# Four graph layers in one kernel: reordering the seam between layer 1 and layer 2

**Trace summary.** One profiled execution on the slowest core, in us unless ns is written; L12 is line 12 of the kernel. 1 busy time (PEld: TensorE's weight loads), 2 busy tenths in 40 slices (PEclk: granted clock), 3 DMA queues, 4 the chain that ended last, 5 costly groups with the idle time before them and its releaser, 6 DMA issues.

```text
span 278.2 us, 5285 instructions; the slowest of 8 cores (273.0 to 278.2 us)
## 1 busy us (share of the span) xinstructions
PE 251.5 (90%) x2007; PEld 137.0 (49%) x2007; DVE 234.7 (84%) x447; ACT 213.3 (77%) x320; POOL 142.6 (51%) x102
## 2 busy tenths in 40 slices
PE   3999999999977889989999999999996797989785
PEld 3552222242244679757677777777772121222223
DVE  4279999999988597679998899999759999999753
ACT  3369888869856898876899888888667999889711
POOL 5000333110041300169999999999201799879920
PEclk9999999999997999999999999999999589598799
DMA  5998000000000200004420000000000000000001
GB/s 141 263 326 276 6 2 1 0 2 0 2 1 0 75 2 1 4 0 151 152 78 0 2 2 2 0 4 4 2 0 0 0 2 0 0 2 1 0 2 75
DMA packets 3913, 11.02 MB, mean 40 GB/s; under 512 B 688, under 2 KB 944, under 8 KB 3888
## 3 DMA queue, kind: packets, MB, share of 16 engines
q1 hardware_dynamic: 3600, 10.16, 11.3%
q10 hardware_dynamic: 288, 0.53, 0.8%
HBM read 10.16 MB, written 0.52 MB: 38 GB/s over the span
## 4 chain that ended last, share of the span: by engine, by line
PE 63%; DVE 18%; POOL 6%; ACT 6%; issue 4%; DMA 1%; DVEq 0%; ACTq 0%
PE psum L526 12%; PE acc L809 7%; PE psum L787 6%; POOL tiles L512 6%; PE acc L665 6%; PE acc L962 6%; PE psum L639 4%; PE psum L772 3%; PE acc L772 3%; PE psum L649 2%; PE psum L600 2%; ACT tiles L1264 2%; DVE ring L1485 2%; DVE tC L1495 1%; PE psum L910 1%
## 5 line engine op out<-in xcount | busy, mean ns | idle before, releaser
L512 POOL TENSOR_TENSOR tiles<-tiles,edge 128x1024 f32<-128x1024 f32 x20 | 47.2, 2401 | 20.4 <-ACT tiles L1265 20.4
L461 POOL TENSOR_TENSOR xs<-xs,tC 128x512 f32<-128x512 f32 x9 | 11.6, 1288 | 64.2 <-DVE tC L1495 64.2
L962 PE MATMUL acc<-tiles,v 128*32 128x512 f32 x128 | 36.5, 736 | 2.9 <-POOL tiles L512 2.9
L1681 DVE CUSTOM_DVE_ANT_0 ring<-psum,maskB 128x1024 f32<-128x1024 f32 x32 | 38.9, 1217 | 0.0
L1070 ACT ACTIVATE ring<-psum 128x1024 f32<-128x1024 f32 x32 | 31.2, 1021 | 8.7 <-PE psum L649 7.4
L476 POOL TENSOR_SCALAR maskB<-v 128x1024 bf16<-128x1024 int32 x8 | 28.9, 3635 | 15.3 <-DVE hn L1358 8.1
L1167 ACT ACTIVATE ring<-ring,small 128x1024 f32<-128x1024 f32 x32 | 36.6, 1145 | 0.2 <-DVE small L1681 0.2
L526 PE MATMUL psum<-ident,ring 128*128 128x128 f32 x256 | 33.6, 274 | 0.0
L526 PEld LDWEIGHTS psum<-ident,ring 128*128 128x128 f32 x256 | 29.4, 140 | 5.6 <-issue 1.9
L1827 DVE SCALAR_TENSOR_TENSOR ring<-psum,vn,edge 128x1024 f32<-128x1024 f32 x24 | 29.0, 1276 | 0.8 <-PE acc L962 0.7
L962 PE MATMUL acc<-ring,v 128*32 128x512 f32 x96 | 27.5, 747 | 0.8 <-DVE hT L1827 0.8
(11 more groups left out here) (302 smaller groups left out, 652.6 us busy)
## 6 DMA issues: line engine op xcount, KB each, us to landing
edge<-in_adjT SPq DMA_DIRECT2D x8, 512.0 KB, 11.2
v<-in_adj SPq DMA_DIRECT2D x8, 512.0 KB, 3.5
xin<-in_x SPq DMA_DIRECT2D x2, 256.0 KB, 3.5
rows<-in_rows ACTq DMA_DIRECT2D x1, 512.0 KB, 7.8
out<-xs SPq DMA_DIRECT2D x2, 256.0 KB, 2.0
wT<-in_matrices SPq DMA_DIRECT2D x1, 320.0 KB, 12.4
wT<-in_matrices SPq DMA_DIRECT2D x1, 256.0 KB, 4.5
w<-in_L_gnn_W SPq DMA_DIRECT2D x2, 64.0 KB, 12.2
```

What stands on the lines that cost most here:

```text
L512: pool.tensor_tensor(tile, tile, edge[:, n % T, :], ALU.mult).then_inc(S["p3_pool"], 1)
L962: last = mm(sums3[32 * h:32 * h + 32, i * HALF:(i + 1) * HALF], v3[:, c, 4 * g + h, :], tile3(n, h)[:, i * HALF:(i + 1) * HALF], start=Fal ...
L1681: v.tensor_tensor_reduce(out=ring[:, w % RING, :], in0=slot[1 - w % 2], in1=maskB[:, w // H0, :], scale=-SCALE, scalar=-FLOOR, op0=ALU.add ...
```

**Old kernel.**

- median of 3 runs: 278.66 us (278.57 to 279.76)
- the profiled execution, time: 280.02 us
- its span on the slowest core: 278.2 us (all cores 273.0 to 278.2)
- TensorE (PE) busy: 251.5 us, 90%
- VectorE (DVE) busy: 234.7 us, 84%
- ScalarE (ACT) busy: 213.3 us, 77%
- GpSimd (POOL) busy: 142.6 us, 51%
- the chain that ended last: PE 63%, DVE 18%, POOL 6%, ACT 6%, issue 4%

**Reference program.**

```python
h = jnp.maximum(_layernorm(x, axis=-1), 0.0)
x = x + _L1_gnn_ref(h, adj, W, a)            # 8 x 1024 x 128
#   Wh = h @ W;  e = leaky_relu(e_src + e_dst^T), masked by adj
#   elu(softmax(e) @ Wh)
h = jnp.maximum(_layernorm(x, axis=-1), 0.0)
x = x + _L2_gnn_ref(h, adj, wq, bq, wk, bk, wv, bv, wo, bo)
#   q, k, v: 4 heads of 32;  scores masked by adj, softmax, times v, times wo
h = jnp.maximum(_layernorm(x, axis=-1), 0.0)
x = x + _L3_gnn_ref(h, adj, adj[None], ...)  # e + softplus(beta) * log(adj + 1e-6), 8 heads of 16
```

**Modification.** In layer 1, six of the eight tiles get the sums of two blocks of the second half right behind those of the first half. The first half's inverse deviation goes from GpSimd to ScalarE. The lower part of the queries is taken behind the second half's normalisation instead of ahead of it. The stacks get two PSUM places and one counter each for keys and for queries, and their order changes. One more of the edge tiles (three instead of two) is prepared inside layer 2's loop, with a distance of 7 units instead of 8.

```diff
-EDGES_LATE = range(6, T)
+EDGES_LATE = range(5, T)
+SUMS_AHEAD = 6
...
             if i == 0:
-                return slot[(2 + 2 * h + of_q) % 3][:, 0:HALF]
-            return (slot[2][:, HALF:N], acc[:, 0, :], slot[2][:, 0:HALF], acc[:, 1, :])[(2 * h + of_q) % 4]
+                return ((slot[2][:, 0:HALF], acc[:, 1, :]), (slot[0][:, 0:HALF], slot[1][:, 0:HALF]))[of_q][h % 2]
+            return ((slot[2][:, HALF:N], slot[2][:, 0:HALF]), (acc[:, 0, :], acc[:, 1, :]))[of_q][h % 2]
...
                 if c == 1:
-                    inverse_deviation(slice(0, T // 2), VAR_2)
                     pool.wait_ge(S["h_ready"], 6)
...
+                h_transposed(2, 0, slot[2])
+                projected(0)
+                pe.wait_ge(S["n1_ready"], NH)
+                values_of(0)
+                stack(0, 0, 0)
+                stack(0, 1, 0)
+                h_transposed(2, 1, slot[2])
+                stack(0, 0, 1)
+                stack(0, 1, 1)
+                projected(1)
                 stack_heads(0, range(2, H0))
                 stack_heads(1, range(0, 2))
...
-                for i in range(2):
-                    for c in range(T):
-                        if i == 0:
-                            pe.wait_ge(S["z1_ready"], 1)
-                            pe.wait_ge(S["v1_ready"], c + 1)
-                            pe.wait_ge(S["p1_ready"], c + 1)
-                        for t in range(T // 2):
...
+                for c in range(T):
+                    pe.wait_ge(S["z1_ready"], 1)
+                    pe.wait_ge(S["v1_ready"], c + 1)
+                    pe.wait_ge(S["p1_ready"], c + 1)
+                    last = sums(0, c, range(T // 2))
+                    if c < SUMS_AHEAD:
+                        sums(1, c, range(0, 2))
+                last.then_inc(S["n1_psum"], 1)
+                for c in range(SUMS_AHEAD, T):
+                    sums(1, c, range(0, 2))
+                for c in range(T):
+                    last = sums(1, c, range(2, T // 2))
+                last.then_inc(S["n1_psum"], 1)
...
                 exponential(0)
                 edge_powers(range(EDGES_EARLY, EDGES_LATE[0] - 1))
+                inverse_deviation(slice(0, T // 2), VAR_2)
                 edge_logarithm(EDGES_LATE[0] - 1)
...
                     for at, c in enumerate(EDGES_LATE):
-                        if w == 8 * at + 5:
+                        if w == 7 * at + 5:
                             edge_logarithm(c)
-                        if w == 8 * at + 9:
+                        if w == 7 * at + 9:
                             edge_power(c)
...
                     if i == 1:
-                        lower_parts(0)
-                    norm_apply(i, hx, xs, ("isd_pool", "isd_ready")[i]).then_inc(S["h_ready"], 1)
+                        lower_parts(0, range(0, 1))
+                    norm_apply(i, hx, xs).then_inc(S["h_ready"], 1)
+                lower_parts(0, range(1, 2))
...
-            stacked_queries(0, range(0, 1))
             values2(0)
-            stacked_queries(0, range(1, 2))
+            stacked_queries(0, range(0, 2))
             lower_parts(1)
```

More of the change, by code:

```diff
@@ L127 @@
     "dve_link act_link pool_link "
-    "k_psum q_psum k0_ready q0_ready k_hi q_hi k_split q_split stack_psum k_stacked q_stacked "
+    "k_psum q_psum k0_ready q0_ready k_hi q_hi k_split q_split kstack_psum qstack_psum k_stacked q_stacked "
     "eps_set var_ready isd_ready isd_pool h_ready hT_psum hT_ready v_psum v_ready "
@@ L565, in project_values @@
                 last.then_inc(S["v_psum"], 1)
-            def stack_heads(i, heads=range(H0)):
[L570 to L589, removed]
@@ new lines, in stack @@
+            def stack(i, h, of_q):
+                cs = slice(i * HALF, (i + 1) * HALF)
+                picked, shift = ((pick_k, 1), (pick_q, 2))[of_q]
+                flat = picked[:, h, :, :].rearrange("p r f -> p (r f)")
+                parts = (k_parts, q_parts)[of_q]
+                stacked_by, done = (("k_stacked", "kstack_psum"), ("q_stacked", "qstack_psum"))[of_q]
+                if h == 0:
+                    pe.wait_ge(S["q_split" if of_q else "k_split"], i + 1)
+                if h >= 2:
+                    pe.wait_ge(S[stacked_by], stacked(i, h - 2))
+                if i == 1 and h == 0 and of_q:
+                    pe.wait_ge(S["v_ready"], 2)
+                if i == 1 and h == 1:
+                    pe.wait_ge(S["k_stacked"], stacked(0, H0 - 1 if of_q else H0 - 2))
+                dst = stack_at(i, h, of_q)
+                mm(dst, flat[:, shift * DH0:shift * DH0 + P], parts[:, 0, cs], start=True, stop=False)
+                mm(dst, flat[:, 0:P], parts[:, 1, cs], start=False, stop=True).then_inc(S[done], 1)
@@ L591, in first_projections @@
+            def stack_heads(i, heads=range(H0)):
+                for h in heads:
+                    stack(i, h, 0)
+                    stack(i, h, 1)
             def first_projections():
@@ L603, in queries_keys, with projected @@
             def queries_keys():
[L605 to L608, removed]
+                def projected(i):
                     project_T(2, slot[0], wT[:, 4 + WK, :], i).then_inc(S["k_psum"], 1)
                     project_T(2, slot[1], wT[:, 4 + WQ, :], i).then_inc(S["q_psum"], 1)
-                    if i == 0:
-                        pe.wait_ge(S["n1_ready"], NH)
-                        values_of(0)
-                        stack_heads(0, range(0, 1))
+                h_transposed(2, 0, slot[2])
[8 more added lines that the diff above has]
+                projected(1)
                 stack_heads(0, range(2, H0))
@@ L761, in layer1, with sums @@
                 keep_clock(acc[:, 0, 0:P], WARM1)
-                for i in range(2):
-                    for c in range(T):
-                        if i == 0:
-                            pe.wait_ge(S["z1_ready"], 1)
-                            pe.wait_ge(S["v1_ready"], c + 1)
-                            pe.wait_ge(S["p1_ready"], c + 1)
-                        for t in range(T // 2):
[L771 to L774, removed]
+                def sums(i, c, ts):
+                    for t in ts:
+                        q = (i * T // 2 + t) * P
+                        last = mm(sums1[i][:, t, 0:P + 1], tiles1[c][:, q:q + P], v1[:, c, 0:P + 1],
+                                  start=(c == 0 and t % 2 == 0), stop=(c == T - 1 and t % 2 == 1))
+                    return last
+                for c in range(T):
[11 more added lines that the diff above has]
+                last.then_inc(S["n1_psum"], 1)
             def layer2():
@@ L1049, in stacked_keys @@
                 for h in heads:
-                    act.wait_ge(S["stack_psum"], 2 * stacked(i, h) - 1)
+                    act.wait_ge(S["kstack_psum"], stacked(i, h))
                     go(ks[:, h, cs], stack_at(i, h, 0), ACT.Copy).then_inc(S["k_stacked"], 1)
@@ L1379, in queries0, with lower_parts @@
                 v.tensor_scalar(q0T[:, cs], first_at(i, 1), cols[:, 0:1], None, ALU.add).then_inc(S["q0_ready"], 1)
-            def lower_parts(i):
+            def lower_parts(i, of=range(2)):
                 cs = slice(i * HALF, (i + 1) * HALF)
                 for parts, src, col, hi, done in ((k_parts, slot[0], 3, "k_hi", "k_split"),
-                                                  (q_parts, slot[1], 2, "q_hi", "q_split")):
+                                                  (q_parts, slot[1], 2, "q_hi", "q_split"))[of[0]:of[-1] + 1]:
                     v.wait_ge(S[hi], i + 1)
@@ L1394, in stacked_queries @@
                 for h in heads:
-                    v.wait_ge(S["stack_psum"], 2 * stacked(i, h))
+                    v.wait_ge(S["qstack_psum"], stacked(i, h))
                     v.tensor_copy(qs[:, h, cs], stack_at(i, h, 1)).then_inc(S["q_stacked"], 1)
```

**After the run.** Run time went up by 1.7%.

The kernel with the change takes 284.15 us (median of 4 runs, 283.99 to 284.43), the kernel before 279.07 us beside it. The ratio is 1.0172, with a 95% interval of 1.0135 to 1.0208: slower by 5.1 us, outside the forecast range, which ended at 283.6 us.

The account below looks back on a forecast made before the run. Two places were taken to decide: the seam of layers 1 and 2 (TensorE's sums, VectorE) and layer 2, where TensorE waits for GpSimd. 278.66 - 1.3 + 3.9 = 281.3 us, range 278.9 to 283.6 us.

Parts of the forecast that it names:

- The seam: Between layers 1 and 2, through TensorE's sums and VectorE: layer 2's scores 1.3 us earlier, first half's normalisation about 0.4 us.
- The stall of TensorE at block 4's inverse sums: Layer 2, end of unit 24: TensorE waits about 3.9 us for GpSimd's 6.0 us of work after the late power.
- The extra logarithm and power: On ScalarE, for the third late edge tile: they cost little by themselves; no size given.
- 278.66 - 1.3 + 3.9: Whole kernel: starting time 278.66 us, less 1.3 us for layer 2's earlier scores, plus 3.9 us of TensorE stall: 281.3 us.
- the drop of TensorE's clock: TensorE after the stall in layer 2: a lower clock would add to the time; no size given.
- GpSimd's late queue: Layer 2, after unit 23's power: GpSimd's multiplication (2.13 us), first degree sum and block 4's inverse sums (3.88 us), 6.0 us in a row.

**Why the prediction was wrong.**

The main cause of the 5.1 us: the last edge tile's power, moved behind unit 23 of layer 2, leaves GpSimd idle for 8.2 to 8.9 us, and this makes two paths to layer 3 late at once. (Places in time are told from the start of layer 1's sums on each core.)

- On TensorE's path, TensorE waits 3.93 us for the inverse sums of layer 2's block 4, and its granted clock is at 0.50 behind that wait, which costs 1.3 to 2.7 us more. VectorE's variances for layer 3 come 3.9 to 5.3 us later than before.
- On GpSimd's path, 24.4 us of work in program order follow the late power, down to the inverse deviation that VectorE's normalisation for layer 3 needs. On six cores it comes 5.3 us later than before (106.0 for 100.7 us), on two 6.3 us.

The two end almost together. VectorE waits 1.05 to 1.29 us for the deviation on six cores. On cores 0 and 3, where the half clock costs most, it waits 0.04 us at most: VectorE's variances, which the deviation needs, are done only 0.1 to 0.2 us before GpSimd takes them up, and the chain of waits stays on TensorE. Core 0 is the slowest of the profiled execution. Layer 3 starts 4.7 to 5.8 us later than before. With the powers back in their early places the kernel runs at 0.9963 of the time before; the kernel before with nothing but the three late edge tiles runs at 1.0261. With the late power kept, but 8.6 us of GpSimd's work left out and the inverse sums of blocks 4 to 6 one place sooner, both paths are short, and it runs at 0.9954.

Point by point:

- The seam was forecast to bring layer 2's first scores 1.3 us sooner, with the first half's normalisation 0.4 us sooner. It brought 1.4 us on six of eight cores and 0.3 us for the normalisation. On cores 1 and 5 only 0.35 us was left, because TensorE's granted clock fell there (see the last section).
- The stall of TensorE at block 4's inverse sums was forecast as 3.9 us. It was 3.93 us, for the reason given: power, multiplication, degree sum and inverse sums of GpSimd in a row. Up to here the forecast held: on six cores TensorE stands 2.6 us later than before, which is 3.9 less 1.3.
- The extra logarithm and power in layer 2's loop were forecast to cost little. In the change the steps from block to block ahead of the stall are 8.73 us as before; with the powers early one step grew by 0.3 us.
- The direction, slower, was right. The step that failed is the sum, "278.66 - 1.3 + 3.9": its only term for the loss is the stall of 3.9 us, and what follows the stall stands at nothing.
- First, the drop of TensorE's clock was named as an addition and got no term. It came, and lengthened the step behind the stall by 1.3 to 2.7 us. On core 0 this is the rest of the loss: 2.6 and 2.7 us make the 5.3 us by which its layer 3 started late.
- Second, GpSimd's late queue was followed only to block 4. The queue goes on. Tile 7's multiplication starts 7.1 to 7.5 us later than before on six cores (81.6 for 74.1 to 74.5 us); the spare time of 1.9 to 2.2 us that GpSimd had ahead of layer 3 swallows part of it, and 5.3 us reach the deviation. So a full clock alone did not help: with 15 products filling TensorE's wait the clock stayed at 1.00 and the step behind the stall was 8.74 us, but VectorE then waited 2.6 us for the deviation on every core, and the time stayed at 1.0209 of before.

The stall was a true reading of one of two late paths. With the three blocks' inverse sums put ahead on GpSimd the stall was gone on all cores, and the time was still 1.0235 of before, since the same queue then held up layer 3 directly: VectorE waited 4.8 us for the deviation. TensorE is busy there for only 1.3 of 4 us, and its clock falls to 0.50 behind that; a deviation that came 1.8 us sooner than in the change gained nothing measurable. What a shorter queue on GpSimd would give with the stall left in was not run; on cores 0 and 3, whose chain stays on TensorE, it could have given little. The edge tiles and the degree sums compete with layer 2's inverse sums for one engine.

The Trainium skill, "TensorE: Matmul & The Clock Gate", says in the table at its head that the queues of ScalarE, VectorE and GpSimd are strictly first in, first out. The trace agrees: inverse sums whose inputs were ready stood behind a multiplication that waited 8.2 us.

**What to carry to other kernels.**

When a wait on an in-order helper engine gets longer, add up all the work that stands behind that wait on this engine, down to the last thing another engine needs from it, and compare with the spare time there: the first stall that follows may be only one place where the delay shows. Before a late producer is accepted, look for the idle time ahead of that engine's last rows; here it was 2 us, and the delay 7.1 to 7.5 us. Give a clock drop that you expect behind a stall a term of its own in the sum. When a stall can be removed and the end does not move, look for a second path that is late from the same cause: here the chain of waits followed one path on two cores and the other on six.

**What the hardware showed that was not expected.**

On cores 1 and 5 the clock also fell at the seam. TensorE waits there 1.09 us for the normalised first half, as on the other cores, and only on these two did the granted clock drop afterwards (core 1, then core 0; the stretch, its length, busy time of PE, PEld, DVE, ACT and POOL with their instructions, the granted clock, DMA share and GB/s):

```profile
112.00:116.00 4.00, 4.00 (x14) 2.63 (x13) 2.95 (x13) 2.48 (x5) 0.00 (x0) 0.58 0.00 0
```

```profile
112.00:116.00 4.00, 2.92 (x14) 1.76 (x13) 3.47 (x13) 3.05 (x7) 0.00 (x0) 1.00 0.01 4
```

It cost these cores 1.0 us up to the first scores. In the profiled execution of before no core lost clock there: from the end of the sums to the first scores all 8 took 13.2 us. In the experiments with the new seam one core lost it with the powers early, one with the inverse sums ahead, two with the products in the stall, and none with fewer degree sums. Why some cores of eight fall with the same program was not tried.

Behind TensorE's wait of 3.93 us in layer 2 the clock stood at 0.50 for about 5 us on core 0; the step there took 10.1 to 11.4 us on all 8 cores, for 8.7 before. The Trainium skill, "TensorE: Matmul & The Clock Gate", Part 1, says that the array runs at 1.2 GHz unless activity releases the full clock. The trace agrees: 0.50 behind the wait of 3.93 us, and 1.00 throughout where 15 products of 0.24 us filled it.
